# Last layer: the second batch's two directions begin 14 rounds later

## The diff under test

A constant `SECOND_BATCH = 14` is added to the delay of the directions n = 2 and 3, on all four engines: they start at rounds 18 and 20 in place of 4 and 6. What they compute, and the order of steps within each stream, is as before.

```diff
+SECOND_BATCH = 14
+
+
 def pe_layer3(k, L):
 ...
-    interleave(*[(behind(pe_mamba(k, m), 2 * n), 1) for n, m in enumerate(L.d)], (ffn, 0.5))
+    interleave(*[(behind(pe_mamba(k, m), 2 * n + SECOND_BATCH * (n // 2)), 1) for n, m in enumerate(L.d)], (ffn, 0.5))
 ...
-    interleave(*[(behind(act_mamba(k, m), 2 * n), 1) for n, m in enumerate(L.d)], (ffn, 0.5))
+    interleave(*[(behind(act_mamba(k, m), 2 * n + SECOND_BATCH * (n // 2)), 1) for n, m in enumerate(L.d)], (ffn, 0.5))
 ...
-    interleave(*[(behind(dve_direction3(k, m, L.d[n - 1]), 2 * n), 1) for n, m in enumerate(L.d)], (ffn, 0.5))
+    interleave(*[(behind(dve_direction3(k, m, L.d[n - 1]), 2 * n + SECOND_BATCH * (n // 2)), 1) for n, m in enumerate(L.d)], (ffn, 0.5))
 ...
-    interleave(*[(behind(pool_mamba(k, m), 2 * n), 1) for n, m in enumerate(L.d)])
+    interleave(*[(behind(pool_mamba(k, m), 2 * n + SECOND_BATCH * (n // 2)), 1) for n, m in enumerate(L.d)])
```

## The program it belongs to

```python
xn = _layernorm(x, axis=-1)
# s: the mixer
xn3 = _rmsnorm(xn, norm_w)
x_f, x_b = (xn3[..., :64], xn3[..., 64:])
out_f = _mamba2(x_f, ...)                              # forward in time
out_b = jnp.flip(_mamba2(jnp.flip(x_b, 1), ...), 1)    # backward in time
s = xn + jnp.concatenate([out_f, out_b], axis=-1) @ op_w.T + op_b
# _mamba2: z, xBC, dt = split(u @ in_w.T); xBC = silu(conv(xBC)), 4 taps
#   h_t = dA_t * h_{t-1} + dtx_t B_t ;  y_t = h_t C_t + x_t D
#   out = rmsnorm(y * silu(z)) @ outp_w.T
# g: the feed-forward block, top 2 of 16 experts and the shared expert
hidden = silu(gate_all) * up_all
g = silu(einsum('nk,nkd->nd', combine, down_all) + shared)
x = x + s * g
```

## Where the time went without the edit

| what | before |
|---|---|
| median of 3 runs | 1805.91 us (1805.19 to 1815.34) |
| profiled execution: its own time, its span | 1810.51 us, 1809.2 us |
| PE busy | 1387.6 us, 77% |
| DVE busy | 993.3 us, 55% |
| ACT busy | 708.0 us, 39% |
| POOL busy | 290.4 us, 16% |
| granted TensorE clock, mean | 0.843 |
| chain of waits by engine | PE 60%, DVE 24%, ACT 8%, issue 4%, POOL 3% |

### One profiled run, no edit

The page is one execution under the profiler, slowest core; times in us unless marked ns, Lnnn a source line. Parts: engine busy times, 40 slices in busy tenths (PEclk is TensorE's granted clock), DMA queues, the critical chain, the costliest instruction groups (busy, mean ns, idle before and its releaser), DMA issues.

```text
span 1809.2 us, 24796 instructions
## 1 busy us (share of the span) xinstructions
PE 1387.6 (77%) x8957; PEld 888.3 (49%) x8974; DVE 993.3 (55%) x2894; ACT 708.0 (39%) x1591; POOL 290.4 (16%) x410
## 2 busy tenths in 40 slices
PE   4899956799694468778877788886899058899895
PEld 3466645588583333433334344533555035566573
DVE  5443365432446867876545546661234455476478
ACT  2255322334221524444642354454344131344342
POOL 0032141520145000000002000000510300032141
PEclk8899976899897678887876889987899557799998
DMA  9000000101001400000010000000110000000000
GB/s 329 27 1 1 1 1 10 61 24 45 15 25 37 175 1 1 1 1 1 1 47 20 24 13 15 13 1 1 57 46 21 25 0 1 1 1 1 1 1 24
DMA packets 44855, 48.46 MB, mean 27 GB/s; under 512 B 3776, under 2 KB 40896, under 8 KB 43456
## 3 DMA queue, kind: packets, MB, share of 16 engines
q1 hardware_dynamic: 38528, 37.42, 6.1%
q0 software_dynamic: 4096, 8.40, 1.6%
q10 hardware_dynamic: 2112, 1.05, 0.2%
HBM read 30.34 MB, written 16.52 MB: 26 GB/s over the span
## 4 chain that ended last, share of the span: by engine, by line
PE 60%; DVE 24%; ACT 8%; issue 4%; POOL 3%; DMA 1%; POOLq 0%; ACTq 0%; DVEq 0%; SPq 0%; another core or an unknown queue 0%
PE banks L338 52%; PE banks L342 6%; DVE weights L2427 4%; ACT arena L2505 2%; DVE arena L2107 2%; PE banks L2350 1%; POOL arena L1662 1%; DVE arena L967 1%; ACT arena L2029 1%; POOL xn L1662 1%; ACT weights L2357 1%; DVE arena L1869 1%; DVE arena L1866 1%; DVE x L417 1%; DVE weights L446 1%
## 5 line engine op out<-in xcount | busy, mean ns | idle before, releaser
L338 PE MATMUL banks<-arena 128*32 128x128 f32 (+7 forms) x3538 | 435.3, 325 | 39.9 <-POOL arena L1414 9.3
L338 PEld LDWEIGHTS banks<-arena 128*128 128x128 f32 (+3 forms) x3538 | 322.0, 182 | 126.3 <-issue 89.3
L338 PE MATMUL banks<-weights 128*128 128x128 f32 (+11 forms) x1527 | 284.8, 340 | 24.9 <-DVE weights L2427 7.7
L338 PEld LDWEIGHTS banks<-weights 128*128 128x128 f32 (+4 forms) x1544 | 155.7, 152 | 147.2 <-issue 98.2
L338 PE MATMUL banks<-arena,weights 128*32 128x512 f32 (+12 forms) x942 | 172.3, 582 | 69.2 <-DVE arena L1375 16.9
L2427 DVE TENSOR_REDUCE weights<-banks 128x1 f32<-128x512 f32 (+5 forms) x344 | 184.1, 596 | 40.1 <-PE banks L338 39.9
L2505 ACT ACTIVATE arena<-banks 128x512 f32<-128x512 f32 x288 | 153.3, 604 | 95.8 <-PE banks L338 94.7
L338 PE MATMUL banks<-xnT,weights 128*128 128x512 f32 (+3 forms) x344 | 176.7, 649 | 2.6 <-DVE weights L2927 2.6
L338 PE MATMUL banks<-weights,arena 128*128 128x128 f32 (+5 forms) x1088 | 167.0, 305 | 14.1 <-ACT arena L909 3.6
L342 PE MATMUL banks<-weights,arena 128*128 128x128 f32 (+1 forms) x672 | 127.4, 302 | 55.0 <-DVE arena L967 23.8
L338 PEld LDWEIGHTS banks<-weights,arena 128*128 128x128 f32 (+3 forms) x1088 | 121.3, 174 | 88.1 <-issue 53.0
(11 more groups left out here) (366 smaller groups left out, 1765.7 us busy)
## 6 DMA issues: line engine op xcount, KB each, us to landing
arena<-w_in SPq DMA_DIRECT2D x2, 2048.0 KB, 9.4
weights<-w_in SPq DMA_DIRECT2D x2, 1838.0 KB, 17.5
sorted<-s SPq DMA_DIRECT2D x2, 1472.0 KB, 21.9
results<-arena SPq DMA_DIRECT2D x46, 64.0 KB, 1.5
sorted<-s SPq DMA_DIRECT2D x1, 2560.0 KB, 26.9
arena<-sorted SPq DMA_DIRECT2D x5, 512.0 KB, 4.3
results<-arena SPq DMA_DIRECT2D x20, 128.0 KB, 1.8
xnT<-sorted SPq DMA_DIRECT2D x10, 256.0 KB, 3.0
```

The lines of the kernel that those rows point to most:

```text
L338: return k.pe.e.matmul(out, lhsT, rhs, start=start, stop=stop, skip_group_check=True)
```

## Forecast, written ahead of the run

PE was taken to bound the later chunk rounds, busy 20.00 of 20 us at full clock, with weaker stretches around. Terms -10 + 3 - 4 - 5 + 5 = -11 us gave 1795 us, 8 in 10 between 1775 and 1815.

## Measured

Change in run time: +0.41%.

Over 20 runs each, the changed kernel takes 1815.91 us (1806.82 to 1819.33) and the kernel before 1807.90 us: ratio 1.0041, interval 1.0028 to 1.0053, so 7.4 us slower (0.41% of 1807.90; the medians differ by 8.0).

The account below looks back on a forecast made before the run.

Parts of the forecast that it names:

- The end gets about 10 us shorter: End of the last layer: first batch's two closings and the last feed-forward step's DVE operations move earlier, about 10 us less.
- 3 us are lost again: Where the first batch's two closings now fall: they hold up DVE earlier, taking back 3 us.
- The second convolutions and the heads spread: Middle convolutions split into two groups beside the other batch's chunks, 4 us back; four heads spread at the opening, 5 us.
- The last 17 rounds, thin with only two directions: About 17 last rounds: perhaps 15 us for 9 us of PE work, so 5 us of new idle, net.
- The way to a slower kernel that I named: Thin rounds at both ends wait between engines, clock falls to 0.72; 15 us each, gains halve: about 1825 us; over 1% slower 0.17.

## Review

### Why the prediction was wrong

Forecast was 11 us less; measured are 7.4 us more. The main cause: the 14 rounds move the closings of batch 0's two directions (each a chain of small DVE operations, about 2 us, and eight updates of s, 2.1 us) from the end, where little was left for PE, to a place ahead of batch 1's last chunks. PE waits 5.57 us for a feed-forward operation queued on DVE behind one direction's updates (2.1 us) and the other's chain (3.0 us there), the granted clock falls from 1.00 to 0.50, and the next string of matmuls takes 10.6 us in place of 6.1. With the closings left out the changed kernel's last layer (from its fourth feed-forward step to the end) is 10.0 us shorter, and that of the kernel before only 5.1 us. So 4.9 of the 7.5 us by which the last layer grew are the closings; without them the two differ by 2.6 us in the traces and by 1.6 us in the timed runs. The timed runs alone put the closings' share at 5.8 of 7.4 us; an estimate from the intervals of the four kernels is 1 to 10 us.

The same traces, with what PE did in this stretch (its 1290 recorded matmul instructions are the same in all of them):

| kernel | last layer, us | PE busy | PE idle |
|---|---|---|---|
| before | 314.0 | 263.5 | 50.5 |
| changed | 321.5 | 270.8 | 50.7 |
| before, closings left out | 308.9 | 263.3 | 45.6 |
| changed, closings left out | 311.5 | 267.1 | 44.4 |
| 28 rounds | 314.9 | 266.1 | 48.8 |
| 28 rounds, closings left out | 311.3 | 267.2 | 44.1 |

The forecast was a sum of idle times, and PE's idle time came out level (50.7 against 50.5 us): the gap at the closings used up what was gained elsewhere. The loss stands in PE's busy time, 7.3 us more for the same instructions, with a granted clock of 0.88 in place of 0.90. About half of it goes with the closings (3.7 us), half does not (3.8 us). How much of it is the clock alone, and how much is matmuls that overlap less, no run separates.

Point by point:

- The end gets about 10 us shorter, since two closings (8.2 us) and a feed-forward step (2.1 us) move out of it: wrong in size. Left out of the kernel before, the two closings save 5.1 us. I added up DVE's durations on the last chain, but PE still worked beside them: with the closings gone, its matmuls until 1782.8 and the last feed-forward step behind them set the end.
- Of that, 3 us are lost again, because these closings now hold up DVE earlier: this is the step that failed most. It measured 10.0 us. I priced the place as lost DVE time between other work; the gap of 5.6 us passes to PE in full, and the matmuls behind it take 4.5 us more at the lower clock. Net, the closings and the feed-forward step were to bring 7 us; the closings cost 4.9. That is 11.9 of the 18.5 us of my error (11 us less forecast, 7.5 more in the last layer).
- The second convolutions and the heads spread, 4 and 5 us of PE's idle time back: about half of it came. Up to the last feed-forward step the changed kernel was 7.7 us quicker (277.5 against 285.2 us, counted from the fifth step), but PE was busy 6.8 us less there (246.7 against 253.5), which is work moved behind it. PE's idle time is 30.8 us against 31.8, but the changed kernel's figure holds the first 4.1 us of the gap at the closings. With the closings left out of both it is 25.7 against 29.8 us, so 4.1 us less. In the first 60 us the granted clock is also better, 0.84 in place of 0.74.
- The last 17 rounds, thin with only two directions, cost 5 us of new idle: together with the point above I had 4 us of gain. Without the closings it is a loss of 2.6 us in the traces: 11.3 us less up to the last feed-forward step (270.6 against 281.9), 14.0 more behind it (32.1 against 18.1). A delay of 28 rounds without the closings has the same length as one of 14 (311.3 and 311.5 us), so the loss doesn't grow with thin rounds. By the table it is not idle time either: PE idles 1.2 us less and is busy 3.8 us more. What makes it busy longer was not isolated.
- The way to a slower kernel that I named, thin rounds that pull the clock down, had the right sign of the clock but the wrong sender. With 14 rounds and no closings these rounds run at 1.00 until 1784, and only the last one or two chunks at the lower level. With 28 rounds and no closings they do reach the lower level by themselves (0.50 from 1764 to 1772), without a longer last layer than with 14.

The clock's fall follows PE's idle stretch: 1.00 until PE stops near 1771, 0.52 in the window in which it does nothing, 0.50 for the matmuls of the next 8 us, then 0.77 and 1.00. These are the two levels, 2.4 and 1.2 GHz: the same eight matmuls take 2.08 us at 0.50 and 1.06 us at 1.00. The Trainium skill, "TensorE: Matmul & The Clock Gate", Part 1, says that the throttled state is the default and that activity releases it; the trace agrees so far, with the fall in PE's idle stretch and 1.00 again in 1788 to 1792 after PE was back at work.

Other runs fit. With the closings cut into six pieces each, the gap of PE is 1.43 us and the last layer 4.3 us shorter than in the changed kernel; DVE is busy 11.33 of 12 us there, and the clock still falls, to 0.65. With the feed-forward block slowed to 0.42 steps a round, so that it ends near round 93, the last layer is 7.3 us shorter, though the closings cause a gap and a clock of 0.50 there as well; its gain over the changed kernel was not traced further. With a delay of 28 rounds and all work done the kernel is level with the one before (ratio 1.0004): the closings cost 3.6 us where they meet the second convolutions. The traces say where the saving lies: the closings cost 4.7 us of idle there against 6.3 us with 14 rounds, and PE's busy time falls by 1.1 us in place of growing by 3.7. Why the clock fares better there was not isolated. How the 10.0 us split into gap and clock is likewise from two traces, one execution each, and no run held the clock fixed.

### What to carry to other kernels

When staggering streams moves a block of work off the end, look at what now stands behind that block in the order of its engine; here two lumps of 2.1 and 3.0 us on an engine that is busy for 55% of the time cost the bottleneck engine 5.6 us of waiting and almost as much again at a lower granted clock. The bill depends on the place: with a delay of 28 rounds the same closings cost 3.6 us. Price work on the last chain by what would be last without it, not by its own duration. A gain in time up to a landmark says little until the bottleneck engine's busy time up to that landmark is compared too. And where a forecast counts idle time only, its sum misses matmuls that take longer.

### What was not expected of the hardware

Beside POOL's work the small operations of a closing were slower. Five of the chain's operations on 128x8 took 0.25 to 0.44 us in the changed kernel between 1771.5 and 1773.8, against 0.17 us each with POOL idle at 1794 to 1796. One of them (L361), with POOL's operations and L360 (timeline):

```profile
1771.50 0.45 POOL L1057 TENSOR_TENSOR arena<-arena 128x128 f32<-128x128 f32 x1 [7.79 <-DVE arena L1010]
1772.02 0.17 DVE L360 SCALAR_TENSOR_TENSOR arena<-arena 128x8 f32<-128x8 f32 x1
1772.03 0.47 POOL L1059 TENSOR_TENSOR arena<-arena 128x128 f32<-128x128 f32 x1
1772.21 0.31 DVE L361 TENSOR_TENSOR arena<-arena 128x8 f32<-128x8 f32 x1
```

L358 (shown above, 1771.54, 0.44 us) and L361 each began while a POOL operation ran and ended within 0.03 us of its end; the other three slow ones did the same. L360, which began 0.01 us before POOL's, took its usual 0.17 us. The chain took 3.0 us in place of 2.1. The Trainium skill, "SBUF — State Buffer", Terms, says that VectorE and GpSimd arbitrate for one pair of ports, which the one that gets it holds for its whole instruction; starts and ends agree with that. No run moved POOL's work away by itself, but with a delay of 28 rounds a chain that met no POOL work (1747.96 to 1750.14) had 0.17 us for every operation.

The length of the last layer up to given feed-forward steps repeats to 0.1 us between executions of kernels that are alike up to there (from the fifth step 124.2 us and 216.2 us with a delay of 14, with and without the closings), while 20 whole executions of one kernel spread over 12 to 13 us. In the eight traces the fourth step starts anywhere from 1488.60 to 1502.45 us, though all kernels are the same up to there: that spread arises ahead of the last layer.
